# Probabilities turned in 32-bit words of two keys, and all other turns on TensorE

**Profiler page.** One profiled execution on the slowest core, in us unless ns is written; L12 is line 12 of the kernel. 1 busy time (PEld: TensorE's weight loads), 2 busy tenths in 40 slices (PEclk: granted clock), 3 DMA queues, 4 the chain that ended last, 5 costly groups with the idle time before them and its releaser, 6 DMA issues.

```text
span 3069.9 us, 57365 instructions; the slowest of 8 cores (3034.9 to 3069.9 us)
## 1 busy us (share of the span) xinstructions
PE 2903.3 (95%) x20256; PEld 1597.9 (52%) x20256; DVE 1604.2 (52%) x2295; ACT 1454.9 (47%) x2082; POOL 120.7 (4%) x227
## 2 busy tenths in 40 slices
PE   3999999999979999998999999999999988999999
PEld 2545555555534444444466666656656654444444
DVE  3525666666622220011399999999999993000000
ACT  3416666666621110001188888888888883000000
POOL 0000000000100100000000000000000010000000
PEclk8889999999989999999999999999999999999999
DMA  9524444444398898546212222232222226577652
GB/s 221 136 34 64 70 66 63 64 70 70 54 206 217 212 241 185 131 97 144 52 36 51 37 40 47 37 51 36 38 51 37 43 46 134 127 151 156 143 130 69
DMA packets 162354, 295.97 MB, mean 96 GB/s; under 512 B 89232, under 2 KB 97424, under 8 KB 148880
## 3 DMA queue, kind: packets, MB, share of 16 engines
q0 software_dynamic: 39568, 155.37, 30.9%
q1 hardware_dynamic: 104080, 103.38, 13.0%
q10 hardware_dynamic: 18432, 33.56, 2.9%
HBM read 386.80 MB, written 41.42 MB: 139 GB/s over the span
## 4 chain that ended last, share of the span: by engine, by line
PE 84%; DMA 9%; issue 3%; DVE 2%; ACT 2%; SPq 0%; ACTq 0%; DVEq 0%; POOL 0%; POOLq 0%
PE PS L331 28%; PE PS L441 26%; PE PS L308 8%; PE PS L319 8%; PE PS L401 8%; DMA PP<-x 4%; PE PS L378 4%; DMA QC<-cst 2%; PE PS L366 2%; DVE stats L465 1%; PE PS L345 1%; ACT wqsb L587 1%; DMA wqsb<-xn 1%; DMA xnT<-wo 1%; ACT cst L646 1%
## 5 line engine op out<-in xcount | busy, mean ns | idle before, releaser
L331 PE MATMUL PS<-xnT,wqsb 128*128 128x512 bf16 x4096 | 1009.8, 382 | 9.3 <-ACT QC L635 4.3
L441 PE MATMUL PS<-xnT,QC 128*128 128x512 bf16 x4096 | 916.5, 381 | 18.6 <-PE PS L441 6.4
L542 DVE SCALAR_TENSOR_TENSOR S<-basesb,PS 128x1024 f32<-128x1024 f32 (+7 forms) x768 | 671.8, 902 | 132.8 <-PE PS L401 127.7
L547 DVE TENSOR_REDUCE cols<-S 128x1 f32<-128x128 f32 (+15 forms) x512 | 658.5, 1286 | 90.6 <-DVE S L542 74.8
L662 ACT COPY PP<-PS 128x1024 bf16<-128x1024 bf16 (+7 forms) x768 | 561.4, 766 | 277.2 <-PE PS L319 276.5
L441 PEld LDWEIGHTS PS<-xnT,QC 128*128 128x128 bf16 x4096 | 400.7, 98 | 506.5 <-issue 34.2
L331 PEld LDWEIGHTS PS<-xnT,wqsb 128*128 128x128 bf16 x4096 | 390.8, 98 | 468.3 <-issue 72.4
L672 ACT ACTIVATE PP<-S,cols 128x128 bf16<-128x128 f32 (+15 forms) x512 | 615.2, 1202 | 13.9 <-DVE cols L547 13.7
L563 DVE TENSOR_TENSOR S<-PS,S 128x512 f32<-128x512 f32 x128 | 88.4, 691 | 822.5 <-PE PS L441 794.5
L308 PE MATMUL PS<-V,PP 128*128 128x129 bf16 x4352 | 332.7, 221 | 68.5 <-ACT cst L646 64.6
L308 PEld LDWEIGHTS PS<-V,PP 128*128 128x128 bf16 x4352 | 277.4, 98 | 216.6 <-issue 160.0
(11 more groups left out here) (54 smaller groups left out, 681.4 us busy)
## 6 DMA issues: line engine op xcount, KB each, us to landing
xnT<-wo POOLq DMA_DIRECT2D x144, 512.0 KB, 23.7
wqsb<-wq POOLq DMA_DIRECT2D x64, 1024.0 KB, 10.2
S<-x SPq DMA_DIRECT2D x128, 256.0 KB, 6.7
out<-S ACTq DMA_DIRECT2D x128, 256.0 KB, 6.5
PP<-x SPq DMA_DIRECT2D x12, 2048.0 KB, 19.5
S<-x SPq DMA_DIRECT2D x4, 2048.0 KB, 14.7
QC<-awt POOLq DMA_DIRECT2D x8, 1024.0 KB, 29.2
xn<-wqsb SPq DMA_DIRECT2D x7, 1024.0 KB, 13.3
```

The source lines that it names most:

```text
L331: mm = E.matmul(bank(6).rearrange("p (t n) -> p t n", t=4), wqs[:, h % 2, k, :], xnT[:, tt * 4:(tt + 1) * 4, k, :], start=(k == 0), stop=( ...
L441: mm = E.matmul(bank(OB[g % 64 % 3]), lhs, wo_r[:, gi % WOS, i % 4, :], start=(i == 0), stop=(i == KO - 1))
L542: E.scalar_tensor_tensor(s_ring(c, s)[:, ka:kz], base[:, S - q0 + ka:S - q0 + kz], SLOPES[h], slot(part % 2)[:, 0:kz - ka], ALU.mult, ALU. ...
L547: E.tensor_reduce(c_nm[s % 4], s_ring(c, s)[:, 0:parts[-1][1]], axis=AX.X, op=ALU.max, negate=True).then_inc(v_m, 1)
```

**Timings so far.**

| | before |
|---|---|
| three timed runs, us | 3065.38, 3185.11, 3221.69 (median 3185.11) |
| the profiled execution's own time, us | 3071.47 |
| its span on the slowest core, us | 3069.9 (all cores 3034.9 to 3069.9) |
| PE busy | 2903.3 us, 95% |
| weight loads (PEld) busy | 1597.9 us, 52% |
| DVE busy | 1604.2 us, 52% |
| ACT busy | 1454.9 us, 47% |
| chain that ended last, by engine | PE 84%, DMA 9%, issue 3%, DVE 2%, ACT 2% |

**Computes.**

```python
xn = _layernorm(x, axis=-1)
x = x + _L0_attn_ref(xn, Wq, Wkv, Wo) + _L0_ffn_ref(xn, A_w, B_w, Wq_w, keys)

# attention
scores = einsum('bqhd,bkd->bhqk', q, k) * scale
bias = slopes[:, None, None] * (pos[None, None, :] - pos[None, :, None])
attn = softmax(where(causal, scores + bias, -inf))
out = einsum('bhqk,bkd->bqhd', attn, v).reshape(b, s, h) @ Wo

# experts
scores = (x @ Wq_w.T) @ keys.T                      # 64 per token
gate = softmax over the 16 largest scores, 0 elsewhere
out = ((x @ A_w.T) * gate per expert) @ B_w.T * 2   # 512 features between
```

**Change tried.** The exponent writes the probabilities of a unit so that key n of the first half of its blocks and key n of the second half lie side by side: two bfloat16 values, one 32-bit word. Where the number of blocks is odd, the middle block is written twice and used once. PE turns 128x128 words at a time, as float32, against a float32 identity, four to a PSUM bank; ACT copies the words, and the value product reads its weights out of them with a step of two elements. Contexts are packed in the same way, two units to a word, turned on PE in the banks of the probabilities, and copied into place by ACT. Keys and gated experts are turned on PE as bfloat16. No transposing DMA is left. The reciprocal of a unit's sum now stands ahead of the maximum in DVE's program. ACT takes all four copies of turned tokens, where DVE took two; a fourth buffer holds normed tokens of the second half; and the no-op that PE ran after each group of the output product, with its wait, is gone.

```diff
+LX = 5
...
+def key_words(c, qt):
+
+    nb = c * 8 + qt + 1
+    return nb, (nb + 1) // 2
...
+def word_turns(c, qt):
+
+    m = key_words(c, qt)[1]
+    return [(a, min(a + 4, m)) for a in range(0, m, 4)]
...
+    identw = sb("identw", [128, 128], F32)
...
+    cst = cst_f[:].rearrange("p (b n two) -> p b two n", b=4, two=2)
+    cst_w = cst_f[:].bitcast(F32).rearrange("p (b n) -> p b n", b=4)
...
-    def tp(part):
-        return bank(4 + part % 2).bitcast(BF16)
+    def tp(turn):
+        return bank(4 + turn % 2)
...
+    def s_halves(c, s):
+
+        nb, m = key_words(c, s % NT)
+        return bass.AP(S_f[:].tensor, s % RING[c] * (4096 // RING[c]),
+                       [[4096, 128], [(nb - m) * 128, 2], [1, m * 128]])
...
+    def p_halves(c, s):
+        m = key_words(c, s % NT)[1]
+        return p_ring(c, s)[:, 0:m * 256].rearrange("p (n two) -> p two n", two=2)
...
-                if 2 <= i < NT + 2:
-                    n = n0 + i - 2
-                    tok = n0 + ORDER[c][i - 2]
-                    E.wait_ge(a_k, n + 1)
-                    E.dma_start_transpose(out=kT[:, tok * 128:(tok + 1) * 128].rearrange("p (a n) -> p a n", a=1),
-                                          in_=kb[:, n % 2, :]).then_inc(t_k[n % 2], 16)
-                if i >= AL + 2:
-                    n = n0 + i - AL - 2
-                    E.wait_ge(v_z, n + 1)
-                    E.dma_start_transpose(out=zgT[:, ORDER[c][i - AL - 2]], in_=zg[:, n % 2, :]).then_inc(t_z[n % 2], 16)
-            for s in range(UN + LAG[c]):
-                u = s - LAG[c]
-                if u >= 0 and u % 4 == 3:
-                    hf = c * 64 + u // 4
-                    t0 = (u % NT) // 4 * 4
-                    E.wait_ge(a_av, c * UN + u + 1)
-                    E.dma_start_transpose(out=QC[:, t0:t0 + 4, u // NT, :], in_=cst[:, hf % 2, :]).then_inc(t_c[hf % 2], 16)
...
         def values(c, u):
+            nb, m = key_words(c, u % NT)
+            pt = pt_ring(c, u).rearrange("p (j n two) -> p two j n", n=128, two=2)
             if c * UN + u:
                 E.wait_ge(a_av, c * UN + u)
-            E.wait_ge(a_t, PART[(c, u + 1)])
-            nb = c * 8 + u % NT + 1
-            for j in range(nb):
-                mm = E.matmul(bank(7)[:, 0:129], pt_ring(c, u)[:, j, :], V1[:, j, 0:129],
-                              start=(j == 0), stop=(j == nb - 1))
+            E.wait_ge(a_t, TURN[(c, "unit", u)])
+            for b in range(nb):
+                half, j = (0, b) if b < m else (1, b - nb + m)
+                mm = E.matmul(bank(7)[:, 0:129], pt[:, half, j, :], V1[:, b, 0:129], start=(b == 0), stop=(b == nb - 1))
             mm.then_inc(p_av, 1)
 
         def transposes(c, u):
+
+            words = p_ring(c, u).bitcast(F32)
             E.wait_ge(a_e, c * UN + u + 1)
-            for i, (ka, kz) in enumerate(unit_parts(c, u % NT)):
-                part = PART[(c, u)] + i
-                if part >= 2:
-                    E.wait_ge(a_t, part - 1)
-                for k in range(ka, kz, 128):
-                    mm = E.transpose(tp(part)[:, k - ka:k - ka + 128], p_ring(c, u)[:, k:k + 128], ident[:])
+            for i, (ma, mz) in enumerate(word_turns(c, u % NT)):
+                turn = TURN[(c, "part", u, i)]
+                if turn >= 2:
+                    E.wait_ge(a_t, turn - 1)
+                for m in range(ma, mz):
+                    mm = E.transpose(tp(turn)[:, (m - ma) * 128:(m - ma + 1) * 128],
+                                     words[:, m * 128:(m + 1) * 128], identw[:])
                 mm.then_inc(p_t, 1)
+
+        def context_transposes(c, hf):
+
+            turn = TURN[(c, "ctx", hf)]
+            E.wait_ge(a_av, c * UN + 4 * hf + 4)
+            E.wait_ge(a_t, turn - 1)
+            for j in range(2):
+                mm = E.transpose(tp(turn)[:, j * 128:(j + 1) * 128], cst_w[:, (2 * hf + j) % 4, :], identw[:])
+            mm.then_inc(p_t, 1)
...
+        def key_transpose(c, i):
+            n, e = c * NT + i, TILE[(c, "k", i)]
+            E.wait_ge(a_k, n + 1)
+            E.wait_ge(a_x, e - 3)
+            E.transpose(turned(e)[:, 0:128], kb[:, n % 2, :], ident[:]).then_inc(p_kt, 1)
+        def expert_transposes(c, i):
+            n, e = c * NT + i, TILE[(c, "z", i)]
+            E.wait_ge(v_z, n + 1)
+            E.wait_ge(a_x, e - 3)
+            for j in range(4):
+                mm = E.transpose(turned(e)[:, j * 128:(j + 1) * 128], zg[:, n % 2, j * 128:(j + 1) * 128], ident[:])
+            mm.then_inc(p_zt, 1)
...
             E.wait_ge(v_z, (c + 1) * NT - 1)
-            query_matmuls(c, 0, 72)
-            E.wait_ge(v_z, (c + 1) * NT)
+            query_matmuls(c, 0, 32)
+            expert_transposes(c, NT - 1)
+            query_matmuls(c, 32, 72)
             E.wait_ge(a_v, (c + 1) * NT)
             E.wait_ge(a_s, (c + 1) * NT)
-            for i in range(2):
-                E.wait_ge(t_k[i], 16 * 4 * (c + 1))
+            E.wait_ge(a_x, TILE[(c, "end")])
+            E.wait_ge(l_idw, 16)
             for s in range(UN):
                 h, qt = divmod(s, NT)
...
-                query_matmuls(c, (76 if c else 72) + 8 * s, 80 + 8 * s)
+                if c == 0:
+                    query_matmuls(c, 72 + 8 * s, 76 + 8 * s)
+                if s >= LX and (s - LX) % 4 == 3:
+                    context_transposes(c, (s - LX) // 4)
+                query_matmuls(c, 76 + 8 * s, 80 + 8 * s)
                 if s >= LAG[c]:
                     values(c, s - LAG[c])
                 if s >= LT:
                     transposes(c, s - LT)
 
-            for i in range(2):
-                E.wait_ge(t_c[i], 16 * (c * 32 + 28))
-                E.wait_ge(t_z[i], 16 * 4 * (c + 1))
+            E.wait_ge(a_t, TURN[(c, "ctx", 55)] + 1)
...
                         E.wait_ge(p_s, part + 1)
                         E.scalar_tensor_tensor(s_ring(c, s)[:, ka:kz], base[:, S - q0 + ka:S - q0 + kz], SLOPES[h],
                                                slot(part % 2)[:, 0:kz - ka], ALU.mult, ALU.add).then_inc(v_b, 1)
+                    if s >= LAG[c]:
+                        one_over_sum(c, s - LAG[c])
                     E.wait_ge(v_b, PART[(c, s + 1)])
                     if c * UN + s >= 4:
                         E.wait_ge(a_e, c * UN + s - 3)
                     E.tensor_reduce(c_nm[s % 4], s_ring(c, s)[:, 0:parts[-1][1]], axis=AX.X, op=ALU.max,
                                     negate=True).then_inc(v_m, 1)
-                if s >= LAG[c]:
+                else:
                     one_over_sum(c, s - LAG[c])
...
+            def context_out(hf):
+                h, half = divmod(hf, 2)
+                turn = TURN[(c, "ctx", hf)]
+                E.wait_ge(p_t, turn + 1)
+                E.copy(QC[:, half * 4:half * 4 + 4, h, :].rearrange("p (x two) n -> p x two n", two=2),
+                       tp(turn)[:, 0:256].bitcast(BF16).rearrange("p (x n two) -> p x two n", n=128, two=2)).then_inc(a_t, 1)
...
-                    for i, (ka, kz) in enumerate(unit_parts(c, u % NT)):
-                        part = PART[(c, u)] + i
-                        E.wait_ge(p_t, part + 1)
+                    for i, (ma, mz) in enumerate(word_turns(c, u % NT)):
+                        turn = TURN[(c, "part", u, i)]
+                        E.wait_ge(p_t, turn + 1)
                         if i == 0 and u >= RING[c]:
                             E.wait_ge(p_av, c * UN + u - RING[c] + 1)
-                        E.copy(pt_ring(c, u)[:, ka // 128:kz // 128, :],
-                               tp(part)[:, 0:kz - ka].rearrange("p (j n) -> p j n", n=128)).then_inc(a_t, 1)
-                if s >= LAG[c]:
+                        E.copy(pt_ring(c, u).bitcast(F32)[:, ma * 128:mz * 128],
+                               tp(turn)[:, 0:(mz - ma) * 128]).then_inc(a_t, 1)
+                if LAG[c] <= s < UN + LAG[c]:
...
                 if s >= RING[c]:
-                    E.wait_ge(p_t, PART[(c, s - RING[c] + 1)])
-                L = c * 1024 + (qt + 1) * 128
-                E.activation(p_ring(c, s)[:, 0:L], s_ring(c, s)[:, 0:L], AF.Exp, bias=c_nm[s % 4]).then_inc(a_e, 1)
+                    E.wait_ge(p_t, TURN[(c, "unit", s - RING[c])])
+                E.activation(p_halves(c, s), s_halves(c, s), AF.Exp, bias=c_nm[s % 4]).then_inc(a_e, 1)
             for f in range(8):
```

More of the change, by code:

```diff
@@ L125, in bank, with turned @@
         return PS[:, i * 512:(i + 1) * 512]
-    def tp(part):
-        return bank(4 + part % 2).bitcast(BF16)
+    def tp(turn):
+        return bank(4 + turn % 2)
+    def turned(e):
+        return bank(2 + e % 4).bitcast(BF16)
     def slot(i):
@@ L152, in build_program @@
     l_r = sems("l_r", 4)
-    l_xn = sems("l_xn", 3)
-    t_k, t_z = sems("t_k", 2), sems("t_z", 2)
-    t_c = sems("t_c", 2)
+    l_xn = sems("l_xn", 4)
     st_wr, st_xn, st_o = sem("st_wr"), sems("st_xn", 2), sems("st_o", 4)
[L160 to L164, removed]
```

(139 more changed lines are left out.)

39 lines of the change are left out of this document (16 added, 23 removed).

**After the run.** The edit cost 2.9% of the run time.

The changed kernel is slower: 1.029 times the time of before, with an interval of 1.0192 to 1.0388. Its profiled execution took 3140.1 us with a span of 3138.4 us; two other runs took 3162.17 and 3161.95. Runs in which the cores of one die had a clearly lower granted clock are left out of every ratio here, so before stands at the 3065.38 us of the table and at a fourth run of 3066.11 us, not at the table's two longer times, and a run of after of 3407.69 us is left out too.

The account below looks back on a forecast made before the run. PE was taken to bound attention, with DVE close behind in the second half. Gains of 17, 55, 20 and 20 us sum to 112 us, from 3,071 to 2,960 us; range 2,885 to 3,080.

Parts of the forecast that it names:

- the term of 96 us: PE turns in attention: 1,712 fewer at about 56 ns, if a word turn costs what a bfloat16 turn costs; 96 us.
- twice the price: PE's turns: a word turn costs double, turns take 287 us for 244, 43 us more; no chance of its own given.
- its other terms: Gains outside the turns: 20 us from the value product's wait and 20 us at the ends of attention.
- The forecast's split of the 96 us: PE turns saved: 17 us in the first half, 79 us in the second, of which 55 us were counted.
- The value product's wait: PE waits 64.6 us for ACT's scaled contexts; earlier reciprocal and nearly halved elements in ACT's copies give back 20 us.
- The ends of attention: PE idles 20 and 17 us there, last contexts in transposing DMAs; without these, 20 us counted as gain.

**Why the prediction was wrong.**

The forecast was 2,960 us, a gain of 112 us; the kernel became 2.9% slower (1.029, interval 1.0192 to 1.0388).

**The main cause: the copy of a turned context stands behind an exponent.** The change turns contexts on PE in the two PSUM banks of the probabilities. ACT's program copies such a context out only after the exponent of the unit before, and PE, which needs the bank for the second turn of a unit of the second half, waits: 84.8 us in 63 waits in the changed kernel, where the turns had no idle time before. With that copy alone moved ahead of the exponent, and no work taken from any engine, the wait was 0.8 us and the kernel took 1.0031 times the time of before, from 1.029; the attention of the second half went from 1110.4 us to 1024.0 us on one core, where the kernel before has 1025.3 us. Of these 86.4 us, 66.6 are PE's waits in the stage (106.4 us in all with the copy behind, 39.8 us ahead). The other 20 us go with a lower clock, of which it isn't shown that the waits alone bring it about. The same 7,780 matmuls kept PE busy for 1009.25 us with the copy behind, at a granted clock of 0.98 of 2.4 GHz over the stage, and for 985.37 us with it ahead, at 1.00; single score products fell to the lower level and took up to 634 ns, where the longest took 379 ns with the copy ahead. The stage in both, the copy behind and then ahead (window, length, busy PE, PEld, DVE, ACT, POOL, granted clock, DMA):

```profile
1516.00:2626.40 1110.40, 1009.25 (x7780) 650.21 (x7778) 950.52 (x1016) 893.10 (x1134) 23.80 (x45) 0.98 0.19 34
```

```profile
1511.90:2535.90 1024.00, 985.37 (x7780) 641.93 (x7778) 947.10 (x1016) 886.25 (x1134) 23.79 (x45) 1.00 0.20 37
```

The chain in front of the copy runs from the value product over the reciprocal, the maximum and the exponent to the copy, and two other parts of the change made it longer. Putting the reciprocal back behind the maximum gave 1.0217 and left 52.0 us of the wait, and writing exponents without a step of two gave 1.0151 and left 71.5 us: both shorten the chain, neither takes the wait away.

**The step that failed first in the sum** was the term of 96 us. The forecast counted 1,712 turns fewer at 56 ns each, "if a word turn costs what a bfloat16 turn costs", and put 17 us (first attention) and 55 us (second) of it into its gain. A word turn costs twice as much. Two timelines of PE on each kernel's slowest core, at a granted clock of 1.00 (start us, us, line): before, seven value products, eight blocks turned, and a score product; after, the same with four words for the eight blocks:

```profile
821.26 0.56 PE L308 MATMUL PS<-V,PP 128*128 128x129 bf16 x7
821.65 0.61 PE L319 MATMUL PS<-identsb,PP 128*128 128x128 bf16 x8
822.10 0.33 PE L401 MATMUL PS<-kT,QC 128*128 128x384 bf16 x1
```

```profile
501.84 0.56 PE L356 MATMUL PS<-V,PP 128*128 128x129 bf16 x7
502.23 0.61 PE L368 MATMUL PS<-identw,PP 128*128 128x128 f32 x4
502.68 0.33 PE L479 MATMUL PS<-kT,QC 128*128 128x384 bf16 x1
```

From the first turn to the score product both take 0.45 us (821.65 to 822.10, 502.23 to 502.68): 56 ns for a block, 112 ns for a word. One turn of words carries the elements of two blocks, so halving the turns buys nothing, and units with an odd number of blocks turn half a word for nothing. The estimate for all turns is 2,560 x 112 = 287 us, where the blocks took 244: 43 us more, 14 for the words and 29 for the 256 turns of contexts that are new on PE. That is the figure that the forecast gave for "twice the price", at which it expected its other terms to cancel the cost, and which it thought the less likely case.

The first attention shows the failed step without the wait, since no context is waited for there and PE is full. The forecast was 17 us less; from its first to its last score product the stage took 8.4 us more, 657.0 us for 648.6 (the same core, before and then after):

```profile
L401 PE MATMUL PS<-kT,QC x384: 219/379/634, 205.0 to 853.6; 128*128 128x512 bf16 x128, 128*128 128x128 bf16 x32, 128*128 128x384 bf16 x32
```

```profile
L479 PE MATMUL PS<-kT,QC x384: 219/379/631, 187.5 to 844.5; 128*128 128x512 bf16 x128, 128*128 128x128 bf16 x32, 128*128 128x384 bf16 x32
```

Words alone are seen where the contexts' copy stands ahead of the exponent and words are used or undone: this stage took 656.2 us with words and 653.6 us with blocks, where 512 turns fewer at 56 ns would have made it 29 us shorter with words. The whole kernel took 1.0031 times before with words and 1.004 with blocks: halving the turns bought no time that can be measured. (The forecast's split of the 96 us puts all 80 small turns of keys and experts on the first half; by half each it is 19 and 77 us, which changes nothing.)

**What the forecast left out** is the wait. It priced the contexts as 256 more turns of PE, and as the end of a transposing DMA; it did not ask who else uses the bank they go to, and when that bank is emptied. The change itself would have allowed the question: it shows three users of two banks in every fourth unit of the second half, and ACT's order.

**The value product's wait** for scaled contexts was forecast to give back 20 us, by the earlier reciprocal and ACT's shorter copies; it fell by 49 us, from 64.6 to 15.5. The mechanism was right and the term too small. Each of the two is worth about half: with the reciprocal put back alone the wait was 38.3 us, and with the words, and so the shorter copies, undone (and the context's copy ahead) it was 41.3 us. The earlier reciprocal also put the maximum behind PE: DVE's reciprocals waited 354.3 us for value products, where they had waited 169.1, and exponents 186.2 us for the maximum, where they had waited 13.7. That is the price of the earlier reciprocal, and in this kernel it lay on the chain to the context's copy.

**The ends of attention** were forecast to give 20 us without the transposing DMAs. PE's idle time there went from 20.2 and 17.3 us to 11.7 and 15.8 us in stretches that are cut a little differently, and the clock from 0.69 and 0.88 to 0.87 and 0.94: about 10 us of idle time.

**Why the kernel with the context's copy ahead is still no faster than before:** its shorter wait for scaled contexts (17.7 us for 64.6) and the ends (some 10 us) are of the size of the dearer turns (43 us by the estimate) and of other waits, among them PE's for the copy of queries, 27.3 us where it was 4.3. This balance was only added up from rows; that the time is 1.0031 times before was measured.

**What to carry to other kernels.**

When a new piece of work joins a buffer ring that others use, read the order of the engine that empties the ring: the piece holds its buffer until the program of that engine comes to the copy, however short the copy is. A short copy on which PE hangs belongs ahead of a long instruction that must wait for something anyway. And before halving the number of instructions by doubling their elements' width, measure one wide instruction against the two narrow ones that it replaces: here one took as long as the two.

**What the runs showed of the hardware.**

A 128x128 turn in 32-bit elements took TensorE 112 ns, against 56 ns in 16-bit elements, at a granted clock of 1.00; its weight load took 142 ns, against 99 ns in the kernel before.

Reading bfloat16 weights with a step of two cost nothing: the weight loads of the value product took 98 ns before and after (L308 and L356), and seven of its products took 0.39 us in either kernel (821.26 to 821.65 and 501.84 to 502.23 in the two timelines above). The Trainium skill, in "TensorE: Matmul & The Clock Gate", section "Weight-path perf modes — Fast Weight Load (FWL) and DoubleRow", says that the fast weight load takes packed or strided columns and is off for FP32. This case's trace agrees as far as it goes: 98 ns strided, 142 ns for float32.

```profile
L356 PEld LDWEIGHTS PS<-V,PP 128*128 128x128 bf16 x4352 | 287.5, 98 | 137.8 <-issue 32.2
L368 PEld LDWEIGHTS PS<-identw,PP 128*128 128x128 f32 x2304 | 248.0, 142 | 105.6 <-issue 100.8
```

Writing bfloat16 with a step of two is not free for ScalarE: the exponent of 2,048 elements took 2593 ns in the changed kernel, and 2003 ns with the same elements written one after the other. The two rows, in that order:

```profile
L762 ACT ACTIVATE PP<-S,cols 128x2048 bf16<-128x2048 f32 x64 | 165.9, 2593 | 50.2 <-DVE cols L619 50.2
```

```profile
L762 ACT ACTIVATE PP<-S,cols 128x2048 bf16<-128x2048 f32 x64 | 128.2, 2003 | 83.3 <-DVE cols L619 83.3
```

The Trainium skill, in "SBUF — State Buffer", section "Door 1: The DMA port swizzle (why `[64,N]` ≈ `[32,N]`)", says that a step is free as long as at least two accesses fall into one 16-byte line, which a step of two bfloat16 elements does. For these writes the measurement differs, by 29%.

The granted clock was not expected to move inside attention. On one core it read 0.98 in seven of ten stretches of the second attention (nine of 100 us, one of 80 us) where PE waited for contexts, 1.35 us at a time on average (84.8 us in 63 waits), and 1.00 in all ten without those waits. The waits alone don't settle it: with 71.5 us in 63 waits (exponents written without a step) and with 52.0 us in 62 (reciprocal behind the maximum), it read 0.98 in one of the ten stretches and 1.00 in nine.
